# Edge loop of a graph layer: the next group's dst products, selection and relation sums moved to the middle of the turn, weighing cut into four pieces

## The edit

The dst products of the next group are split in two halves that TensorE makes behind message 3 and message 6 of the turn. VectorE selects them ahead of the last ten additions, and TensorE sums the relations between message 13 and message 14. For this ScalarE builds the dst one-hots one turn earlier (for n + 2, at the turn's end), and the order of its one-hot squares, the break sums and their copies changes. VectorE weighs four tiles at a time in four pieces spread over the turn, and message matmuls wait for the piece of their own four tiles. The rolled loop runs LOOPS = 7 times three turns in place of 8, the last turns are unrolled. The shapes of the matmuls, and what is computed, stay the same.

```diff
--- before.py
+++ after.py
@@ -209,6 +209,7 @@
         SLOTS = 18
+        LOOPS = (NSG - 3) // 3
         idle = sb("idle", [P, 2])
         ohT = edging([P, SG, P])
...
@@ -573,42 +574,46 @@
             def square_dst(n):
                 act.wait_ge(S("dst_bc_here"), (n + 1) * 16)
-                act.wait_ge(S("dsc_ps"), n)
+                act.wait_ge(S("dsc_ps"), n * 2)
                 s_.activation(ohT[:, :, :], dst_bc[:, :, :], ACT.Square, bias=step_no[:, 0:1], scale=-1.0).then_inc(S("dst_bc_taken"), 1)
...
                 s_.activation(ohT[:, :, :], ohT[:, :, :], ACT.Relu, bias=ones[:, 0:1], scale=-1.0).then_inc(S("ohT_ready"), 1)
+            def stage_sums(n):
+                s_.activation(brk2[:, :], brk_sum[:, ds(n, 1), :].rearrange("p g k -> p (g k)"), ACT.Copy).then_inc(S("sums_here"), 1)
             def stage_breaks(n):
                 s_.activation(brk_g[:, :], brk[:, ds(n, 1), :].rearrange("p g e -> p (g e)"), ACT.Copy).then_inc(S("breaks_here"), 1)
-                s_.activation(brk2[:, :], brk_sum[:, ds(n, 1), :].rearrange("p g k -> p (g k)"), ACT.Copy).then_inc(S("breaks_here"), 1)
             def take_breaks(n):
...
                 s_.activation(chunk_row[0:1, 2:4, :, 1:SG + 1], pb[4][0:1, 2 * P:4 * P].rearrange("p (k t h) -> p k h t", k=2, h=H), ACT.Copy).then_inc(S("breaks_taken"), 1)
-            def turn(g_, u, third, scores=True, messages=True, more=True):
+            def turn(g_, u, third):
+                n, slot = g_ + 1, (u + 1) % 3
+                scores, more, more2 = (True, True, True) if not isinstance(g_, int) else (g_ + 1 < NSG, g_ + 2 < NSG, g_ + 3 < NSG)
                 if not scores:
                     return
-                n, slot = g_ + 1, (u + 1) % 3
                 act.wait_ge(S(f"rows_here{slot}"), (third + (u + 1) // 3 + 1) * SG * 16)
                 s_.activation(a_src[:, :, :], rows[:, slot, :, F:ROW], ACT.Copy).then_inc(S("asrc_ready"), 1)
-                if more:
-                    square_dst(n + 1)
-                    square(n + 1, (u + 2) % 3, 0, 6)
                 act.wait_ge(S("scoreT_ps"), n + 1)
                 s_.activation(fifth[:, :], pb[4][:, 0:P], ACT.Copy, scale=0.2).then_inc(S("fifth_ready"), 1)
                 if more:
-                    dst_one_hots(n + 1)
+                    square(n + 1, (u + 2) % 3, 0, 6)
                 act.wait_ge(S("ends_ps"), n + 1)
-                act.wait_ge(S("breaks_taken"), n + 1)
                 s_.activation(chunk_row[0:1, 0:2, :, 1:SG + 1], pb[5][0:1, 0:2 * P].rearrange("p (k t h) -> p k h t", k=2, h=H), ACT.Copy).then_inc(S("ends_taken"), 1)
+                if more:
+                    square(n + 1, (u + 2) % 3, 6, 9)
                 act.wait_ge(S("carried"), n + 1)
                 s_.activation(carry_flat[0:1, :, :].rearrange("p k (t h) -> p k t h", h=H), carry_both, ACT.Copy).then_inc(S("carry_ready"), 1)
                 if more:
-                    square(n + 1, (u + 2) % 3, 6, SG)
+                    square(n + 1, (u + 2) % 3, 9, 12)
+                    take_breaks(n + 1)
+                    square(n + 1, (u + 2) % 3, 12, SG)
+                    one_hots(n + 1, (u + 2) % 3)
                 act.wait_ge(S("fac_ps"), n + 1)
                 s_.activation(pb[5][:, 16:16 + H], pb[5][:, 8:8 + H], ACT.Exp).then_inc(S("fac_ready"), 1)
...
@@ -617,21 +622,26 @@
                 act.wait_ge(S("w_ps"), n + 1)
                 s_.activation(rows[:, slot, :, F:ROW], pb[0][:, 0:P].rearrange("p (t h) -> p t h", h=H), ACT.Copy).then_inc(S("w_ready"), 1)
-                if more:
-                    take_breaks(n + 1)
-                    one_hots(n + 1, (u + 2) % 3)
+                if more2:
+                    stage_sums(n + 2)
+                    square_dst(n + 2)
+                    dst_one_hots(n + 2)
             act.wait_ge(S("proj_taken"), NB + 1)
             square_dst(0)
             dst_one_hots(0)
+            stage_sums(0)
             stage_breaks(0)
             take_breaks(0)
-            turn(-1, -1, 0, messages=False)
-            with act.Fori(0, NSG // 3) as i:
+            stage_sums(1)
+            square_dst(1)
+            dst_one_hots(1)
+            turn(-1, -1, 0)
+            with act.Fori(0, LOOPS) as i:
                 for u in range(3):
                     turn(i * 3 + u, u, i)
-            for g_ in range(NSG // 3 * 3, NSG):
-                turn(g_, g_ % 3, NSG // 3, scores=g_ + 1 < NSG, more=g_ + 2 < NSG)
+            for g_ in range(LOOPS * 3, NSG):
+                turn(g_, g_ % 3, g_ // 3)
             act.wait_ge(S("acc_added"), STEPS + 3)
...
@@ -849,41 +859,44 @@
             regs = [pe.alloc_register(f"pe_block{k}") for k in range(8)]
-            def dst_scores(n):
-                for half in range(2):
-                    bs = load_blocks(pe, brow[0:1, ds(n * SG + half * 8, 8)], NB - 1, regs)
-                    pe.wait_ge(S("ohT_ready"), n + 1)
-                    for t in range(half * 8, half * 8 + 8):
-                        ins = mm(pb[2 + half][:, t % 8 * H * R:(t % 8 + 1) * H * R], ohT[:, t, :],
-                                 adst[:, ds(bs[t % 8], 1), :].rearrange("p b k -> p (b k)"), start=True, stop=True)
+            def dst_scores(n, half):
+                bs = load_blocks(pe, brow[0:1, ds(n * SG + half * 8, 8)], NB - 1, regs)
+                pe.wait_ge(S("ohT_ready"), n + 1)
+                for t in range(half * 8, half * 8 + 8):
+                    ins = mm(pb[2 + half][:, t % 8 * H * R:(t % 8 + 1) * H * R], ohT[:, t, :],
+                             adst[:, ds(bs[t % 8], 1), :].rearrange("p b k -> p (b k)"), start=True, stop=True)
                 ins.then_inc(S("dsc_ps"), 1)
             def breaks(n):
-                pe.wait_ge(S("breaks_here"), (n + 1) * 2)
+                pe.wait_ge(S("sums_here"), n + 1)
                 for k in range(2):
                     ins = tr(pb[4][0:1, (2 + k) * P:(3 + k) * P], brk2[:, k:k + 1], ident[:, :])
                 ins.then_inc(S("breaks_ps"), 1)
-            def turn(g_, u, third, scores=True, messages=True, more=True):
+            def sum_relations(n):
+                pe.wait_ge(S("breaks_taken"), n + 1)
+                pe.wait_ge(S("sel_ready"), n + 1)
+                for r in range(R):
+                    ins = mm(pb[4][:, 0:P], sel[:, r, :, :].rearrange("p t h -> p (t h)"), ident[:, :], start=r == 0, stop=False)
+                ins.then_inc(S("sel_taken"), 1)
+            def turn(g_, u, third, messages=True):
                 n, so, slot, mo = g_ + 1, (u + 1) % 3, u % 3, u % 3
+                scores, more = (True, True) if not isinstance(g_, int) else (g_ + 1 < NSG, g_ + 2 < NSG)
                 def send(t0, t1):
...
                         if t == 0:
                             pe.wait_ge(S("oh_ready"), g_ + 1)
-                        if t % 8 == 0:
-                            pe.wait_ge(S("msg_ready"), g_ * 2 + t // 8 + 1)
+                        if t % 4 == 0:
+                            pe.wait_ge(S("msg_ready"), g_ * 4 + t // 4 + 1)
                         pe.wait_ge(S("acc_added"), g_ * SG + t + 1)
                         mm(sums[(u * SG + t) % 3][:, 0:ROW], oh[mo][:, t, :], rows[:, slot, t, :], start=True, stop=True).then_inc(S("msg_ps"), 1)
...
                     send(0, SG)
                     return
-                pe.wait_ge(S("breaks_taken"), n + 1)
-                pe.wait_ge(S("sel_ready"), n + 1)
-                for r in range(R):
-                    mm(pb[4][:, 0:P], sel[:, r, :, :].rearrange("p t h -> p (t h)"), ident[:, :], start=r == 0, stop=False)
                 pe.wait_ge(S("asrc_ready"), n + 1)
                 mm(pb[4][:, 0:P], a_src[:, :, :].rearrange("p t h -> p (t h)"), ident[:, :], start=False, stop=True).then_inc(S("scoreT_ps"), 1)
...
@@ -891,11 +904,17 @@
                     ins = tr(pb[5][0:1, k * P:(k + 1) * P], col, ident[:, :])
                 ins.then_inc(S("ends_ps"), 1)
-                send(3, 6)
+                if more:
+                    dst_scores(n + 1, 0)
+                send(3, 4)
                 pe.wait_ge(S("carry_ready"), n + 1)
                 for k in range(2):
                     ins = mm(pb[5][:, k:k + 1], carry_flat[0:1, k, :], ones[0:1, 0:1], start=True, stop=True)
                 ins.then_inc(S("seg0_ps"), 1)
+                send(4, 6)
+                if more:
+                    breaks(n + 1)
+                    dst_scores(n + 1, 1)
                 send(6, 9)
                 pe.wait_ge(S("seg0_taken"), n + 1)
...
@@ -905,22 +924,22 @@
                 send(11, 13)
                 if more:
-                    breaks(n + 1)
+                    sum_relations(n + 1)
                 send(13, 16)
-                if more:
-                    dst_scores(n + 1)
-            dst_scores(0)
             breaks(0)
+            for half in range(2):
+                dst_scores(0, half)
+            sum_relations(0)
             turn(-1, -1, 0, messages=False)
```

(57 more changed lines are left out.)

## The program it belongs to

```python
xn = layernorm(x)
# relational graph attention, per edge (src, dst, type)
h_all = einsum('nf,rof->rno', xn, W).reshape(R, N, H, D)
h_src, h_dst = h_all[edge_type, src], h_all[edge_type, dst]
scores = einsum('ehd,hd->eh', h_src, attn_src) + einsum('ehd,hd->eh', h_dst, attn_dst)
scores = where(scores > 0, scores, 0.2 * scores)
amax = maximum(segment_max(scores, dst), 0.0)
w = exp(scores - amax[dst])
w = w / (segment_sum(w, dst) + 1e-12)[dst]
gnn = segment_sum(h_src * w[..., None], dst)
x = x + gnn + linear_attention(xn)
x = x + slice_attention(layernorm(x))
```

## Baseline

| | before |
|---|---|
| time, median of 3 | 1283.41 us |
| profiled execution, its time | 1286.14 us |
| its span | 1284.4 us |
| TensorE (PE) busy | 1049.5 us, 82% |
| VectorE (DVE) busy | 756.7 us, 59% |
| ScalarE (ACT) busy | 579.7 us, 45% |
| GpSimd (POOL) busy | 485.3 us, 38% |
| mean granted clock of TensorE | 0.873 of full speed |

### Profiler output for the unedited kernel

One profiled execution on the slowest core, in us unless ns is written; L12 is line 12 of the kernel. 1 busy time (PEld: TensorE's weight loads), 2 busy tenths in 40 slices (PEclk: granted clock), 3 DMA queues, 4 the chain that ended last, 5 costly groups with the idle time before them and its releaser, 6 DMA issues.

```text
span 1284.4 us, 17926 instructions
## 1 busy us (share of the span) xinstructions
PE 1049.5 (82%) x4694; PEld 775.3 (60%) x4695; DVE 756.7 (59%) x1562; ACT 579.7 (45%) x1344; POOL 485.3 (38%) x515
## 2 busy tenths in 40 slices
PE   3999999997886687787787787777777845999798
PEld 3877777775455566566566565565565631333587
DVE  3622222226893476766767767767667785777333
ACT  2234334342232655555556556556456103775053
POOL 3100000004744066566566666566566041333000
PEclk9799999998896688888888888788788776999599
DMA  7122222222413235434445345345344010000011
GB/s 250 41 102 101 116 120 101 101 103 100 125 43 101 69 118 154 131 118 154 128 123 162 120 130 158 117 127 161 115 128 127 3 49 1 0 0 0 1 45 55
DMA packets 42395, 125.03 MB, mean 97 GB/s; under 512 B 9731, under 2 KB 21249, under 8 KB 35842
## 3 DMA queue, kind: packets, MB, share of 16 engines
q0 software_dynamic: 20288, 57.31, 16.3%
q1 hardware_dynamic: 18366, 64.28, 12.9%
q10 hardware_dynamic: 3716, 3.15, 0.7%
HBM read 93.16 MB, written 31.55 MB: 97 GB/s over the span
## 4 chain that ended last, share of the span: by engine, by line
PE 65%; DVE 17%; issue 8%; ACT 4%; DVEq 3%; POOL 2%; SPq 1%; DMA 0%; ACTq 0%; POOLq 0%
PE bank L878 16%; PE bank L791 14%; PE bank L857 9%; PE bank L886 5%; PE bank L1038 3%; DVE arena L1231 3%; PE bank L780 3%; DVE work L1163 3%; DVE work L1201 2%; DVEq L51 2%; PE bank L958 2%; ACT work L660 2%; PE bank L965 2%; PE bank L738 1%; PE bank L902 1%
## 5 line engine op out<-in xcount | busy, mean ns | idle before, releaser
L440 POOL DMA_INDIRECT arena<-table,idxT x416 | 399.2, 960 | 267.1 <-PE bank L878 134.0
L878 PE MATMUL bank<-arena,weights 128*128 128x264 f32 x576 | 192.8, 480 | 41.8 <-DVE arena L1231 40.7
L1231 DVE TENSOR_TENSOR arena<-arena,bank 128x264 f32 x416 | 177.7, 427 | 60.5 <-PE bank L878 42.5
L791 PE MATMUL bank<-arena,spare 128*128 128x264 f32 x800 | 189.5, 391 | 7.1 <-ACT arena L526 7.1
L878 PEld LDWEIGHTS bank<-arena,weights 128*128 128x128 f32 x576 | 123.3, 237 | 77.2 <-DVE arena L1231 55.9
L791 PEld LDWEIGHTS bank<-arena,spare 128*128 128x128 f32 x800 | 149.2, 192 | 31.0 <-ACT arena L526 7.5
L1135 DVE COPY arena<-bank 128x264 f32<-128x264 f32 x100 | 43.2, 432 | 130.8 <-PE bank L791 130.8
L1222 DVE TENSOR_TENSOR arena<-arena,bank 128x2048 f32<-128x2048 f32 x52 | 117.7, 2264 | 0.0
L857 PEld LDWEIGHTS bank<-adst,work 128*128 128x128 f32 x832 | 103.2, 202 | 22.4 <-issue 19.7
L857 PE MATMUL bank<-adst,work 128*128 x832 | 109.1, 289 | 8.9 <-ACT work L581 4.7
L428 POOL TENSOR_TENSOR x_sb<-x_sb,bproj_b 128x6400 f32<-128x6400 f32 x1 | 13.7, 13720 | 256.4 <-PE bank L773 256.4
(11 more groups left out here) (268 smaller groups left out, 1540.7 us busy)
## 6 DMA issues: line engine op xcount, KB each, us to landing
dst_bc<-dstl SPq DMA_DIRECT2D x26, 1024.0 KB, 5.3
table<-arena SPq DMA_DIRECT2D x25, 1056.0 KB, 3.9
arena<-table,idxT POOLq DMA_INDIRECT x416, 2.8
x_sb<-in_x SPq DMA_DIRECT2D x1, 3072.0 KB
out<-spare SPq DMA_DIRECT2D x24, 128.0 KB
arena<-in_L_gnn_W ACTq DMA_DIRECT2D x1, 2048.0 KB
tiles<-arena SPq DMA_DIRECT2D x1, 1032.0 KB, 5.2
weights<-in_L_mix_Wkv ACTq DMA_DIRECT2D x1, 512.0 KB
```

The lines of the kernel that those rows point to most:

```text
L440: g.indirect_dma_start(rows[:, g_ % 3, t, :], None, table_rows, bass.IndirectOffsetOnAxis(idxT[:, k:k + 1].bitcast(U32), 0)).then_inc(S(f" ...
L791: ins = mm(pb[2 + r % 2][:, 0:ROW], xnT[:, s, c, :], w_t[:, c, r, :], start=(c == 0), stop=(c == FC - 1))
L878: mm(sums[(u * SG + t) % 3][:, 0:ROW], oh[mo][:, t, :], rows[:, slot, t, :], start=True, stop=True).then_inc(S("msg_ps"), 1)
L1231: tt(at, at, sums[(u * SG + t) % 3][:, 0:ROW], ALU.add).wait_op(S("acc_added"), added_before, "sem-ge").then_inc(S("acc_added"), 1)
```

## Measured

Change in run time: -5.9%.

The changed kernel took 1208.58 us, median of 4 runs (1203.52 to 1212.63), against 1284.45 us (1283.18 to 1286.30) for the kernel before: ratio 0.9406, 95% interval 0.9365 to 0.9447, some 76 us less. The predicted value was 1234 us, the range 1210 to 1264: the direction was right, the gain was half as large again as forecast.

The account below looks back on a forecast made before the run. The prediction took VectorE's wait for dst products as built into each edge-loop group, above GpSimd's gather floor. Removing 3.7 us and giving back 1.5 nets about 2.2 us over 23 to 24 groups, some 50 us: 1234 us, range 1210 to 1264.

Parts of the forecast that it names:

- VectorE's wait of 3.7 us a turn for the dst products: Edge loop: VectorE's largest wait, 48.0 us in the 300 us window, goes as the products run during carry and scans.
- what is given back: Edge loop: 1.5 us a group returned for relation sums between messages 13 and 14, products before message 7, and finer waits.
- the relation sums at 2.02 and at 3.51 us: After selection in the edge loop: their exposed start goes; between messages 13 and 14 PSUM buffers cover about 1.3 of 2.02 us.
- the slower side: Edge loop: TensorE's fixed order delays carry, seg0 and message products at lower clock, outweighing the vanished wait; 1305 us, slower 0.07.
- a wait that the forecast had seen: Edge loop: VectorE waits for message products, 19.1 us in the 300 us window, 1.5 us a group.
- 300 us over 13 counted waits: Edge loop: a group's length read from VectorE's waits for dst products in the window, 23.1 us.
- the forecast turn of 20.9 us: Edge loop: a group falls from 23.1 to 20.9 us, a net gain of about 2.2 us.
- 23 to 24 turns: Edge loop: the count of groups in steady state that multiplies the gain per group, some 50 us less.
- slightly more expensive: VectorE's weighing in the edge loop: 2.28 us becomes two pieces of about 1.2 us, estimated from half the size.
- The floor: Edge loop: GpSimd issues a gather every 1.24 us, 19.8 us a group, so at most about 3 us a group is won.

## Looking back

### Why the prediction had the direction right and the gain too small

The change moved the next group's dst products (32 small matmuls of the destination scores), their selection and the relation sums into the middle of the edge loop's turn, and cut VectorE's weighing from two halves into four pieces. It took the kernel from 1284.45 to 1208.58 us, ratio 0.9406 (0.9365 to 0.9447). The forecast was 1234 us, within 1210 to 1264.

**The main cause of the measured gain is two things of like size: TensorE's clock, which no longer falls in most turns, and VectorE's vanished wait for the dst products.** The usual turn went from 23.9 to 20.5 us. In the old order, with TensorE kept busy by products that nobody reads, the clock stayed at 1.00 and the turn took 22.0 us (the kernel 1239.54 us, against 1286.16 without them). So 1.9 us of the 3.4 are the clock's, and the 1.5 us from 22.0 to 20.5, both at clock 1.00, are what the new order and the pieces give together. The new order with the weighing in two halves, TensorE kept busy as well, took 1186.79 us. The changed kernel is 22 us above it, since its four pieces cost VectorE time (0.5 us a turn) and three of its turns still lose the clock (2.8 us each).

| variant | time | usual turns | granted clock in them |
|---|---|---|---|
| before | 1284.45 us | 23.9 us | 0.86 |
| before, TensorE kept busy | 1239.54 us | 22.0 us | 1.00 |
| four pieces alone | 1328.66 us | 24.9 and 26.3 us | 0.86 and 0.81 |
| move alone, two halves | 1260.87 us | 20.9, 24.5, 26.3 us | 0.87, 0.71, 0.73 |
| move alone, TensorE kept busy | 1186.79 us | 20.0 us | 1.00 |
| both, the change | 1208.58 us | 20.5 us, three of 23.3 | 1.00, three at 0.78 |

**Right: VectorE's wait of 3.7 us a turn for the dst products goes.** It summed to 48.0 us in a window of 300 us, and to 0.2 us after. The products, 1.99 and 1.90 us, now run while VectorE does the carry, the scans and additions.

**Too small: what is given back.** The forecast took 1.5 us a turn for the relation sums between messages 13 and 14 and for finer waits, and so 2.2 us net. With the move alone, at equal, full clock, VectorE's wait for message products went from 0.9 to 7.8 us in four turns, 1.7 us a turn, most of it the one wait of 1.78 us behind the sums, and the net was 22.0 - 20.0 = 2.0 us a turn. With the pieces the net was 1.5 us, so the whole change gives back 2.2 us.

**The step that failed: the forecast left TensorE's clock out of the sum.** It read the relation sums at 2.02 and at 3.51 us, put the longer ones down to a lower clock behind TensorE's idle time, and used the clock only for the slower side; the rows show TensorE idle for 1.60 and 1.62 us ahead of the two, so the idle time alone does not tell them apart. These rows also lie in the only two turns after the first where the clock was mostly up, at a mean of 0.92 and 0.93. In the usual turn before, at 0.86, it is the message products that run slowly: VectorE weighed half a group in 2.25 us, TensorE idled 2.3 us for a free bank, and its granted clock was then 0.50, the lower of its two levels, for 6 to 7 us. These slow message products kept VectorE waiting 2.0 us a turn, a wait that the forecast had seen (1.5 us a group by its count) and took to remain. With TensorE kept busy in the old order nearly all of it went (8.8 to 0.9 us in four turns), and the 25 turns took 550.0 us in place of 592.4, 42.4 of the 46.6 us that the kernel gained. The Trainium skill, page "TensorE: Matmul & The Clock Gate", section "A second HAM failure mode: psum-queue depth-cycling", tells of a kernel in which short idle times between groups of matmuls make the clock swing between its two levels. This trace agrees, with stretches at 1.00 and at 0.50 in one turn of the kernel before.

**A smaller error, and luck with it: the turn itself.** 300 us over 13 counted waits gave 23.1 us. Measured from copy to copy, the turns of before average 23.7 us (592.4 us in 25 turns); the window held 12.7 turns. The gain of 2.2 us does not depend on this number, but the forecast turn of 20.9 us does, and it lies near the measured 20.7 us only because a turn of before that was 0.6 us too short met a gain that was 0.8 us too small (3.0 us measured). Counting 23 to 24 turns where there are 25 took away another 2 to 4 us.

**What the four pieces do was misjudged in kind.** They were taken as slightly more expensive and otherwise an accompaniment. By themselves, in the old order, they made the kernel 44 us slower (1328.66 us), since the relation sums, 2.02 us in the usual turn, ran under the first half of the weighing, and a piece of 1.21 us does not cover them: VectorE then waits 2.8 us a turn for the scores. The clock has a part in this too: those sums ran mostly at its lower level and took 3.6 us a turn. With the sums moved away, the pieces are worth 52 us (1260.87 to 1208.58), but not by starting messages earlier at a given clock. They cut TensorE's idle time ahead of the first message from 2.06 to 0.8 us, and the clock stays at 1.00 in all turns but three after the first and the last one (0.92). That it is this idle time is shown in part: with eight products that nobody reads in that place, and two halves of weighing, 11 of 24 turns kept the full clock, and it took products in two more places for all of them to keep it. Where the clock is held by other means, they cost 0.5 us a turn (20.5 against 20.0). Of this 0.45 us is a wait of VectorE for its own instruction issue ahead of the rescaling, 1.8 us in four turns. It is absent with halves. What is issued there was not tried by itself; by the order of the code it may be the load of 16 block numbers, which a weighing of 2.27 us would cover and one of 1.20 us would not.

**The floor nearly held.** A turn of at least 19.8 us was read from GpSimd's gathers, 1.24 us each, and from it that no more than about 3 us a turn could be won. The fastest kernel here has usual turns of 20.0 us and four late ones of 19.6 to 19.8, with gathers 1.23 us each by the same count. That is 3.9 us less than the usual turn of before: the room was larger than 3 us because the turn of before was read too short.

**What stays open.** What exactly brings the clock down. The share of idle time does not tell it: in the usual turn TensorE was idle 5.2 of 23.9 us before, at clock 0.86, and 4.8 of 20.4 us after, at 1.00. What differs is that the longest wait in it fell from 2.3 to 1.6 us, and no run varied that alone; the pieces in the old order, with a longest wait of 1.9 us, did not keep the clock. With the first gap alone filled, in the moved order with halves, the kernel took 1239.32 us: the same loose stretch of 2 us, TensorE busy 0.65 and 0.28 us in it, kept the clock in one turn and lost it in the next (0.64 and 0.29). Filling one gap of the changed kernel left its time as it was, 1208.44 us. The Trainium skill, page "TensorE: Matmul & The Clock Gate", section "What's actually happening", says that what the monitor behind the clock counts by runs free and does not start over with a kernel. By that, the same gap may or may not bring the clock down, as in those two turns; no run here shows that this is the reason. The clock does go with the time from run to run: the changed kernel's four runs lie between 1203.52 us at a mean clock of 0.932 and 1212.63 us at 0.923.

### What to carry to other kernels

Before pricing a change of order, read the granted clock turn by turn and find the idle time ahead of each fall: what the change does to that idle time is a term of the sum, here 1.9 us a turn beside the 1.5 us net of the wait that the change was about. Read it in a usual turn: the stretch that the forecast was read from held two unusual ones. A long instruction can cover another engine's work, so look what runs beneath it before cutting it up; test the two parts of such a change apart, since here one alone gave 1.7%, the other alone lost 3.4%, and both together gave 5.9%. Measure a turn from mark to mark, not by counting waits in a window.

### What the runs showed of the hardware

Products that nobody reads made the kernel faster. With 14 products of 128x128 a turn written to idle PSUM space, TensorE had more to do, 19.46 us busy of a turn in place of 18.64, and the turn went from 23.88 to 22.05 us. With 12 a turn in the moved order the kernel came to 1186.79 us, the fastest here. And a low clock can outlast by far the idle time ahead of it: with the move alone, one idle stretch of 2.06 us was followed by 16 us at clock 0.50 before the full clock came back, although the trace has TensorE busy without a pause from the end of the idle stretch on. Nor does an idle stretch of that length always cost the clock: in one turn of the kernel before TensorE did nothing from 708 to 710 us, and its granted clock stayed at 1.00.
